# Mixing two heads in one matmul, moving weight loads and norm factors into the attention stage, and spreading the late routing

### Which function is being tuned?

```python
# 16 heads, nope 128, rope 64, value 128; queries through a 384-wide latent, keys and values through a 128-wide one
scores = einsum('bhqd,bhkd->bhqk', query, key_s) * SCALE      # causal
attn = einsum('bhqk,bhkd->bhqd', softmax(scores), v)
x = layernorm(x + attn @ o_w.T)
# per batch: int8-like linear, smoothing factor s per column, then rounding of x / s and w * s
h = smooth_quant_linear(x, guw); gate, up = split(h)
x = layernorm(x + smooth_quant_linear(silu(gate) * up, dw))
# 8 dense experts, F = 512, weighted per token by the router
inh = sigmoid(x @ Wr / temperature)
weights = exp(-abs(inh - 1/e) / 0.1) * in_zone   # or the best two, where no expert is in the zone
x = layernorm(x + sum_e weights[e] * ((silu(x @ Wg[e]) * (x @ Wu[e])) @ Wd[e]))
```

### Which lines change?

The transposed probabilities of both heads of a pair are kept, and one `mix` per batch multiplies both heads, in two halves of 256 rows, into two PSUM banks. In odd steps the next query's product stands ahead of the projection of tiles 2 and 3. The weights of the quantised stage are loaded in the last pair of heads. The norm factors of batches 0 and 1 are computed, and their rows normalised, before the attention stage ends; those of batches 2 and 3 are computed in the quantised stage in two parts. In the expert stage the last batch's router steps stand at inner tiles 0, 1 and 2, and the token sums start earlier.

```diff
-        raw_v = m.sb("raw_v", [P, 2, KL])
-        raw_o = m.sb("raw_o", [P, 2, D])
+        raw_v = m.at("raw_v", [P, 2, KL], F32, g.raw_at)
+        raw_o = m.at("raw_o", [P, 2, D], F32, g.raw_at + 2 * KL * 4)
...
+        HALVES = (mixed, outp)
+        MIX = ((0, 0, 1), (1, 0, 1), (0, 1, 2), (1, 1, 2), (1, 3, 2), (1, 2, 3))
+
+        def half_of(half):
+
+            return HALVES[half][:].rearrange("p (h n) -> p h n", h=2)
+
+        def mix_rows(half, k):
+
+            first = max(2 * half, k)
+            at = sum(S - i * P for i in range(k)) + (first - k) * P
+            return slice(at, at + (2 * half + 2 - first) * P), slice((first - 2 * half) * P, 2 * P)
+
+        def mix_at(x, half):
+
+            return x[:, :, 2 * half * P:(2 * half + 2) * P]
...
+        w1 = m.at("w1_rows", [P, PAIR, KD, D], F32, g.weights_at)
+        w2 = m.at("w2_rows", [P, PAIR, KD, INNER], F32, g.weights_at + PAIR * KD * D * 4)
+        g.early_weights = w1, w2
+        g.kept_at = nc.sbuf_base
+        g.norm = (g.stats, kept("norm_mean_var", [P, NT, 2], 2 * NT), kept("norm_inv", [P, NT], NT),
+                  kept("norm_variance", [P, NT], NT), kept("norm_t", [P, NT], NT), kept("norm_carry", [P, 2], 8))
+        g.shift = kept("norm_shift", [P, NT], NT)
...
-            load_outputs(0)
-            with sp.Fori(1, NP) as p:
-                sp.wait_ge(wq_ready, 2 * p)
-                sp.wait_ge(wr_ready, p)
-                load_queries(sp, g, io, p)
-                sp.wait_ge(wo_ready, 2 * p)
+            for p in range(NP):
+                sp.wait_ge(wq_ready, 2 * p + 2)
+                sp.wait_ge(wr_ready, p + 1)
                 load_outputs(p)
-
+                if p + 1 < NP:
+                    sp.wait_ge(wo_ready, 2 * p + 2)
+                    load_queries(sp, g, io, p + 1)
+            sp.wait_ge(front_mm, FRONT * (NP - 1) + front_index(NS - 2, True) + 1)
+            for w, sem, name in ((w1, g.w1_in, "w_gate_up"), (w2, g.w2_in, "w_down")):
+                for u in range(PAIR):
+                    sp.dma_start(w[:, u], io[name].rearrange("b (t p) n -> b p t n", p=P)[u]).then_inc(sem[u], 16)
...
-            def mix(j, s, n_out):
-
-                b = s // 2
-                past(pe, mix_ready, j)
-                if n_out is not None:
-                    pe.wait_ge(out_added, n_out)
-                for i, (k, ready) in enumerate(((0, 1), (1, 2), (3, 2), (2, 3))):
+            def mix(n, b, j):
+
+                past(pe, out_added, QB * n)
+                for i, (half, k, ready) in enumerate(MIX):
                     pe.wait_ge(turn_lo, 3 * j + ready)
-                    t = b * QB + k
-                    last = split_matmul(nc, mixed[:, k * P:S], g.val_hi[:, t, :], g.val_lo[:, t, :],
-                                        pt_at(pt_hi, k), pt_at(pt_lo, k), i == 0, i == QB - 1)
-                last.then_inc(mix_mm, 1)
+                    rows, cols = mix_rows(half, k)
+                    tile = b * QB + k
+                    last = split_matmul(nc, half_of(half)[:, :, cols], g.val_hi[:, tile, :], g.val_lo[:, tile, :],
+                                        pt_hi[:, :, rows], pt_lo[:, :, rows], k == 0, k == (2 if half else 1))
+                    if k == (2 if half else 1):
+                        last.then_inc(mix_mm, 1)
 
...
                         if back:
                             turn(j - 1, (s - 1) % NS, (2,), NG * (j + 1))
-                            mix(j - 1, (s - 1) % NS, None)
+                            mix(B * p + s // 2 - 1, (s // 2 - 1) % B, j - 1)
                         rest = 1
                     else:
                         n = B * p + s // 2 - 1
@@ -747,19 +778,18 @@
                                 pe.wait_ge(wo_ready, 2 * p + 2)
                             project(n, (0, 1))
                         turn(j - 1, s - 1, (2,), NG * (j + 1))
-                        if out:
-                            project(n, (2, 3))
                         if len(uses) > rest and uses[rest][1] == "query":
                             front_one(*uses[rest])
                             rest += 1
-                        mix(j - 1, s - 1, QB * (n + 1) if out else None)
+                        if out:
+                            project(n, (2, 3))
                     for i in range(rest, len(uses)):
                         front_one(*uses[i])
 
             over_pairs(pe, pair)
             j = NS * NP - 1
             turn(j, NS - 1, (0, 1, 3, 2), NG * (j + 1))
-            mix(j, NS - 1, QB * (B * NP - 1))
+            mix(B * NP - 1, B - 1, j)
             project(B * NP - 1, range(QB))
...
-            def mix(j, h):
-                act.wait_ge(mix_mm, j + 1)
-                nc.scalar.activation(mix_hi[:, h, :], mixed[:], ACT.Copy).then_inc(mix_hi_ready, 1)
+            def mix(n):
+                for half in range(2):
+                    act.wait_ge(mix_mm, 2 * n + half + 1)
+                    nc.scalar.activation(mix_at(mix_hi, half), half_of(half), ACT.Copy).then_inc(mix_hi_ready, 1)
 
...
+                    rounded = [(i, use) for i, use in enumerate(uses) if use[0] in ("rope", "query")]
+                    for i, (kind, a) in reversed(rounded) if first and s == 1 else rounded:
+                        front_one(kind, p, a, index + i)
+                    if back and s % 2 == 0:
+                        mix(B * p + s // 2 - 1)
...
+            act.wait_ge(g.factors_ready, 1)
+            for b in range(PAIR):
+                norm_rows(nc, g.norm, g.shift, lambda t: g.res[:, t, :], range(b * QB, b * QB + QB)).then_inc(g.normed_act, 1)
...
                     else:
                         n, b = B * p + s // 2 - 1, (s // 2 - 1) % B
                         out = not (first and s == 1)
                         use(("rope",))
-                        turn(j - 1, (0, 1))
+                        turn(j - 1, 0, (0, 1))
                         if out:
-                            add(n, b, (0, 1), last and s > 1)
-                        turn(j - 1, (2,))
-                        if out:
-                            add(n, b, (2, 3), last and s > 1)
+                            add(n, b, (0, 1))
+                        turn(j - 1, 0, (2,))
                         normalise(j, 1)
                         use(("query",))
-                        mix(j - 1, 0)
+                        if out:
+                            add(n, b, (2, 3), range(QB) if last and s > 1 else ())
                         if s == 5 and not last:
                             split_rotary(p + 1)
...
-            turn(NS * NP - 1, (0, 1, 2))
-            mix(NS * NP - 1, 1)
+            turn(NS * NP - 1, 1, (0, 1, 2))
+            mix(B * NP - 1)
+            act.wait_ge(g.factors_ready, 1)
+            for b in range(PAIR):
+                norm_rows(nc, g.norm, g.shift, lambda t: g.res[:, t, :], range(b * QB, b * QB + QB)).then_inc(g.normed_act, 1)
 
         @block.vector
         def _(dve):
@@ -869,20 +903,21 @@
                     last = nc.vector.tensor_scalar(row, row, row_inv[:, h, q:q + 1], None, ALU.mult)
                 last.then_inc(probs_ready, 1)
 
-            def turn(j, parts):
+            def turn(j, h, parts):
                 for i in parts:
                     dve.wait_ge(turn_hi, 3 * j + i + 1)
                     for k in ((0,), (1, 3), (2,))[i]:
-                        last = nc.vector.tensor_tensor(pt_at(pt_lo, k), turned_at(k),
-                                                       pt_at(pt_hi, k).bitcast(F32), ALU.subtract)
+                        last = nc.vector.tensor_tensor(pt_at(pt_lo, h, k), turned_at(k),
+                                                       pt_at(pt_hi, h, k).bitcast(F32), ALU.subtract)
                     last.then_inc(turn_lo, 1)
 
-            def mix(j, h):
-                dve.wait_ge(mix_hi_ready, j + 1)
-                nc.vector.tensor_tensor(mix_lo[:, h, :], mixed[:], mix_hi[:, h, :].bitcast(F32),
-                                        ALU.subtract).then_inc(mix_ready, 1)
-
-            def add(n, b, tiles, complete=False):
+            def mix(n):
+                for half in range(2):
+                    dve.wait_ge(mix_hi_ready, 2 * n + half + 1)
+                    nc.vector.tensor_tensor(mix_at(mix_lo, half), half_of(half), mix_at(mix_hi, half).bitcast(F32),
+                                            ALU.subtract).then_inc(mix_ready, 1)
+
+            def add(n, b, tiles, complete=()):
 
                 for t in tiles:
                     bank = outp if t % 2 == 0 else mixed
@@ -890,9 +925,14 @@
                     dve.wait_ge(out_mm, QB * n + t + 1)
                     nc.vector.tensor_tensor(row, bank[:], row, ALU.add).then_inc(out_added, 1)
                 if complete:
-                    for t in tiles:
+                    for t in complete:
                         dve.wait_ge(out_added, QB * n + t + 1)
```

(151 more changed lines are left out.)

25 lines of the change are left out of this document (11 added, 14 removed).

### What did one profiled run look like?

How to read it: one execution, slowest core, us unless ns; L and a number is a source line. 1 busy time by engine, 2 the same in 40 slices (tenths; PEclk the granted TensorE clock), 3 DMA queues, 4 the chain that set the end, 5 groups by cost and what they waited for, 6 DMA issues and landing times.

```text
span 2076.6 us, 27440 instructions
## 1 busy us (share of the span) xinstructions
PE 1988.9 (96%) x9817; PEld 1646.2 (79%) x9824; DVE 1335.0 (64%) x2825; ACT 819.1 (39%) x1762; POOL 675.9 (33%) x550
## 2 busy tenths in 40 slices
PE   8899999999999999966799999999999899999997
PEld 6688888888888888855578788878888788888786
DVE  6777777777777777778773344634357845555456
ACT  5444444444444444435333132323335433333332
POOL 2221111111111111102421233133304576667772
PEclk9999999999999999986999999999999999999999
DMA  6000000000000000030202222021202101111101
GB/s 215 27 13 15 14 14 13 14 13 14 13 14 13 14 13 1 1 122 0 92 25 58 81 71 68 14 71 61 71 21 81 42 21 61 41 61 61 61 21 41
DMA packets 63962, 86.61 MB, mean 42 GB/s; under 512 B 16128, under 2 KB 28288, under 8 KB 63872
## 3 DMA queue, kind: packets, MB, share of 16 engines
q1 hardware_dynamic: 50560, 82.27, 11.6%
q10 hardware_dynamic: 13312, 3.15, 0.8%
HBM read 78.07 MB, written 4.19 MB: 40 GB/s over the span
## 4 chain that ended last, share of the span: by engine, by line
PE 45%; DVE 4%; ACT 1%; issue 0%; DMA 0%; ACTq 0%; DVEq 0%
PE ring_bank L91 13%; PE ring_bank L93 13%; PE ring_bank L92 13%; PE side_bank L91 2%; PE side_bank L92 2%; PE side_bank L93 2%; DVE sum_x L2327 1%; PE side_bank L1608 0%; DVE ring_bank L2255 0%; DVE h_lo L2257 0%; ACT h_hi L1936 0%; DMA late_quantised_t<-late_quantised_rows 0%; PE side_bank L1662 0%; ACT L1932 0%; DVE ahead L2211 0%
## 5 line engine op out<-in xcount | busy, mean ns | idle before, releaser
L950 POOL TENSOR_TENSOR qrot_swapped<-qrot_swapped,sin 128x512 f32<-128x512 f32 x31 | 40.2, 1298 | 579.0 <-DVE qrot_swapped L843 579.0
L91 PE MATMUL ring_bank<-hi_down,h_hi 128*128 128x512 f32 x512 | 201.6, 394 | 6.8 <-DVE h_lo L2257 6.8
L785 ACT ACTIVATE probs<-score_bank,neg_max 128x512 f32<-128x512 f32 (+3 forms) x256 | 132.8, 526 | 174.1 <-DVE neg_max L860 174.1
L93 PE MATMUL ring_bank<-hi_down,h_lo 128*128 128x512 f32 x512 | 200.3, 391 | 0.0
L2295 DVE SCALAR_TENSOR_TENSOR res<-ring_bank,weight,res 128x512 f32<-128x512 f32 x128 | 92.0, 748 | 162.5 <-PE ring_bank L93 162.3
L2424 POOL TENSOR_TENSOR lo_gate<-raw_gate,hi_gate 128x512 fp32r<-128x512 f32 x36 | 46.7, 1296 | 382.3 <-ACT hi_gate L1837 380.3
L2255 DVE TENSOR_TENSOR ring_bank<-ring_bank,silu 128x512 f32<-128x512 f32 x72 | 50.2, 697 | 164.1 <-ACT silu L1932 163.8
L91 PE MATMUL ring_bank<-xt_hi,hi_gate 128*128 128x512 f32 x372 | 148.9, 400 | 1.4 <-DVE xt_lo L2171 1.4
L93 PE MATMUL ring_bank<-xt_hi,lo_gate 128*128 128x512 f32 x372 | 145.1, 390 | 0.0
L92 PE MATMUL ring_bank<-xt_lo,hi_gate 128*128 128x512 f32 x372 | 145.0, 390 | 0.0
L1932 ACT ACTIVATE silu<-ring_bank 128x512 f32<-128x512 f32 x72 | 43.1, 598 | 233.5 <-PE ring_bank L93 218.2
(11 more groups left out here) (469 smaller groups left out, 5781.4 us busy)
## 6 DMA issues: line engine op xcount, KB each, us to landing
raw_gate<-in_w_g SPq DMA_DIRECT2D x16, 1024.0 KB, 5.2
raw_up<-in_w_u SPq DMA_DIRECT2D x16, 1024.0 KB, 7.7
raw_down<-in_w_d SPq DMA_DIRECT2D x16, 1024.0 KB, 5.2
res<-in_x SPq DMA_DIRECT2D x4, 1024.0 KB, 9.4
raw_o<-in_w_o_t SPq DMA_DIRECT2D x8, 512.0 KB, 4.0
out_y<-res SPq DMA_DIRECT2D x8, 512.0 KB, 2.9
x_t<-in_x_t SPq DMA_DIRECT2D x3, 1024.0 KB, 6.8
raw_q<-in_wq_nope SPq DMA_DIRECT2D x8, 384.0 KB, 3.3
```

The lines of the kernel that those rows point to most:

```text
L91: nc.tensor.matmul(out, w_hi, x_hi, start=start, stop=False)
L93: return nc.tensor.matmul(out, w_lo, x_hi, start=False, stop=stop)
L785: last = nc.scalar.activation(probs_at(h, q, 0, SEEN[q]), score_at(q), ACT.Exp, bias=neg_max[:, h, q:q + 1], accum_out=row_sum[:, h, q:q + 1])
L950: nc.gpsimd.tensor_tensor(rot_swapped[:], rot_swapped[:], g.sin[:], ALU.mult).then_inc(rope_swapped, 1)
```

### How long did it take before?

| what | value |
|---|---|
| time, median of 3 executions | 2076.3 us (2075.99 to 2077.61) |
| profiled execution: own time; span | 2078.47 us; 2076.6 us |
| busy over the span: TensorE, VectorE, ScalarE, GpSimd | 1988.9, 1335.0, 819.1, 675.9 us |
| 73 to 831 us (attention): TensorE, VectorE busy | 747.65, 563.34 of 758 us, granted clock 1.00 |
| 900 to 920 us: TensorE busy, granted clock | 11.39 of 20 us, 0.83 |
| 920 to 940 us: TensorE busy, granted clock | 9.19 of 20 us, 0.71 |
| 1620 to 1630 us: TensorE, VectorE busy | 5.51, 8.68 of 10 us, granted clock 0.66 |
| 908 to 1020 us: VectorE top (L1162) waits for TensorE | 3.3 us in 4 waits |

### Did it help?

Run time went down by 0.92%.

| | before | after |
|---|---|---|
| median time | 2076.95 us (2075.99 to 2078.39) | 2058.18 us (2057.07 to 2059.59) |
| ratio after / before, 95% interval | | 0.9908 (0.9893 to 0.9924) |
| span of the profiled execution | 2076.6 us | 2057.7 us |
| TensorE busy, matmuls recorded | 1988.9 us, 9817 | 1979.0 us, 9625 |
| VectorE busy | 1335.0 us | 1343.7 us |

The kernel is 18.8 us faster: 2056 us was forecast, in a range of 2044 to 2067. The kernel after has 192 matmuls fewer, which is 6 for each of 32 pairs of heads and batch.

What follows compares the result with a forecast made beforehand. In attention TensorE was taken as the bound, busy 747.7 of 758 us. The terms 9 + 1 - 1.5 + 7.5 + 4.5 sum to 20.5 us saved, giving 2056 us, with a range of 2044 to 2067.

Steps and rivals of the forecast that it cites:

- Attention, the joint mix: Attention on TensorE: 18 matmuls instead of 24 per batch and head pair save 0.28 us for each of 32, 9 us.
- The next query ahead of the last two tiles: Attention: the next query ahead of the last two projected tiles covers its split with longer work, 1 us gained.
- The end of the attention stage: End of attention: both heads are mixed behind the last transpose instead of one, 1.5 us lost.
- The quantised stage: Its start: some 9 us of weight and normalisation waits go, about 1.5 us return for remaining norm factors; net 7.5 us.
- The late routing: Late batch's routing: one step per inner tile, two sums moved forward, gives back 4.5 of TensorE's 6.8 us h_lo wait.
- The way to the other side, the lump of two mixes delaying the next maxima,: Attention: a 3.6 us lump delays maxima and projection banks 0.5 us in 64 steps, 32 us lost, 2088 us; slower: 0.04.

### Why was the prediction right?

The prediction summed four places, and the whole was off by 2 us: 20.5 us forecast, 18.8 measured. The main cause is the joint mix. Multiplying both heads in one instruction turns 24 matmuls per batch and pair of heads into 18 over the same columns. With only that undone, at its new place, the kernel took 2069.3 us against 2058.2: 11.1 us of the 18.8. The kernel before was 0.8 us slower in that round, and the two traces have 0.33 us for each of 32 mixes, 10.6 us.

That the total came so near is in part luck. The joint mix and the order brought more than forecast, the late routing brought less, 2.5 us were lost in a place that the sum left out, and 2.0 us came in places that it did not have.

- *Attention, the joint mix: 9 us forecast.* The mechanism held and the size was a little low. Per batch and pair, 0.28 us were forecast and 0.33 measured (10.28 us for an even step, 10.61 with one head per matmul at the same place); against the kernel before it is 0.31 (3.61 us for the joint mix, 1.92 and 2.00 for the two single ones). A 128-wide matmul is followed by the next in 0.11 us, a 256-wide one in 0.11 to 0.12: the narrow one costs about as much as one twice as wide. The 0.17 us that the first 256-wide matmul takes behind a 128-wide one was in the forecast; where the last few hundredths come from is open.
- *The next query ahead of the last two tiles: 1 us forecast.* This term was too small. Against the kernel before, the order gives 0.4 us in steps 5 and 6 of each pair of heads, about 3 us in all: the mix of step 6 waited for the low part of the transposed probabilities in each pair (seven waits from 130 to 870 us, 1.2 us in all), and from the first step 4 to the last the kernel after has no such wait. That is two fifths of the 3 us; where the rest comes from was not tried. But the move is not an extra beside the joint mix. With the query last again the kernel took 2115.1 us, slower than before the change, since TensorE then waits for the split of the query in each odd step (32 waits, 49.8 us). The joint mix has to be made together with the move; the move alone was not tried.
- *The end of the attention stage: minus 1.5 us forecast.* It was minus 2.6. Both heads are mixed behind the last transpose, and TensorE waits 2.75 us for the low part of the transposed probabilities there, with no mix of the other head to fill it; before, that wait was 0.85 us.
- *The start of the attention stage: left out of the prediction.* The kernel after is 2.5 us behind at step 4 of the first pair. The mix of the first head used to stand between the next query and the output weights. Without it TensorE waits 2.05 us ahead of the output weights instead of 1.12, and 1.37 us ahead of the scores instead of 0.24. The granted clock falls to 0.81 and 0.85 in the two windows of 10 us from 100 to 120, that is to the half level (1.2 of 2.4 GHz) for part of them, and the scores run at half pace: the 512-wide matmuls of step 2 follow each other in 0.43 us instead of 0.23. With eight unused matmuls put into the first gap the clock stayed at 1.00 and step 2 took 11.15 us instead of 13.07.
- *The quantised stage: 7.5 us net forecast.* It was 6.9, but by two errors that nearly cancel. The forecast took 9 us out of two waits, 7.5 us of TensorE for the weights and 3.3 us of VectorE for tiles that ScalarE had yet to normalise, and gave 1.5 back for the remaining norm factors. The two waits are not a sum: 2.8 of VectorE's 3.3 us end at 915.64, in the same stretch as TensorE's 7.5, which end at 914.49, and they end with TensorE's transposes of the weights. TensorE transposed the normalised rows at 917.96 without waiting for ScalarE at all. All 6.9 us are gained by the transposes of the smoothing factors (929.62 before, 915.68 after), and from there to the expert stage both kernels take 70.1 us, so the 1.5 us did not show. The cause was named too narrowly as well. With the weights loaded late again the kernel took 2060.3 us, only 2.1 more, within the spread of the runs, and its trace keeps 5.0 of the 6.9 us: most of the gain comes from rows that are normalised early and transposed first.
- *The late routing: 4.5 us forecast.* It was 2.9 between the two traces. With that part undone the kernel took 3.75 us more, of which its trace has 2.8 us in this stretch. The forecast expected 4.5 of the 6.8 us that TensorE waits for the low part of the hidden rows. VectorE's small operations of the routing did not get fewer, they only moved; in this stretch the wait fell from 6.5 to 4.2 us. That is 2.3 of the 2.9 us. The clock gave about 0.4: behind the wait seven 512-wide matmuls were followed by the next in 0.43 us instead of 0.23 before the change, and five after it.
- *The way to the other side, the lump of two mixes delaying the next maxima,* did not happen. TensorE waits for the low part of the mixed rows only once, at the very end of the stage (1.4 us, as before), and from the second pair of heads to the seventh the steps of a kind stayed within 0.02 us of each other.

The leads also grew by 1.0 us through the experts of the first two batches, and by 1.0 us behind the late routing. These were not followed up.

The spacing of the narrow matmuls agrees with the Trainium skill, "TensorE: Matmul & The Clock Gate", section "LDWEIGHTS (loading the stationary operand)": a weight load takes its columns over 1.2 GHz, for 128 columns an estimate of 107 ns, and the trace has 0.11 us between 128-wide matmuls that each bring new weights. The Trainium skill, "TensorE: Matmul & The Clock Gate", section "Back-to-back issue gap", gives a sustained 131 ns for 512 columns and 81 ns for 128; here they are 0.23 and 0.11 us, and the measurement decides.

### What carries over to other kernels?

Where every matmul brings its own 128 columns of weights, one of 128 columns of data cost as much time here as one of 256 (0.11 and 0.12 us), so two operands that share the weights should share the instruction. Such a merge takes a block of work out of one step and doubles it in another: look for what that block was hiding, and put something else in its place in the same change. And before crediting a wait for a transfer to the transfer, ask what else was ready to run: with rows normalised early and transposed first, 5.0 of the 6.9 us gained at the start of the quantised stage stayed although the weights were loaded as late as before. Two waits of different engines that lie in the same stretch are one wait; adding them counts it twice.

### What did the runs show of the hardware?

At the start of the attention stage, waits of 2.05 and 1.37 us in TensorE with two matmuls between them went with a fall of the granted clock to its half level (0.81 and 0.85 in two windows of 10 us), and one step took 1.9 us more (13.07 against 11.15 us). With eight useless matmuls in the first gap, and waits of 0.26 and 1.35 us left, the clock stayed at full. In the routing stretch the clock's loss did not follow the length of the wait in proportion: behind a longest wait of 5.2 us (before), 5.1 us (late routing undone) and 4.2 us (after), 7, 11 and 5 matmuls were followed by the next in 0.43 us instead of 0.23, about 1.4, 2.2 and 1.0 us lost.
